# Both heads of a pair in one Toeplitz load: DRAM copies laid out by pair, one run of 1152 numbers per partition

### Which function is being tuned?

```python
# layer 0: a linear layer with a low-rank part from the two best of 8 experts
base = einsum('btd,od->bto', x, W)
logits = einsum('btd,ed->bte', x, Wr) + one_hot(ids) * 5.0
topw, topi = top_k(logits, 2)
gates = sum(one_hot(topi) * softmax(topw)[..., None], axis=-2)
h = einsum('btd,erd->bter', x, A)
x = x + base + 2.0 * einsum('bter,bte,eor->bto', h, gates, B)
# layer 1: a causal convolution over the length, one kernel K[h] of 512 numbers per head
K = 2.0 * einsum('hn,hnl->hl', Ct, exp(dtA[:, :, None] * arange(512))).real
y = irfft(rfft(x, n=1024) * rfft(K, n=1024)[None], n=1024)[..., :512]
y = (y + x * D[:, None]) * (arange(512)[None, :] < length[:, None])[:, None, :]
x = x + y
```

### What was edited?

The 16 copies in DRAM lie by pair of heads: for each pair 16 copies of its two rows of 640 numbers. One DMA per pair reads, for each partition, one run of 1152 numbers (640 + 512): the first head's 512, the 128 zeros ahead of the second head's row as they fall in the shifted run, and the second head's 512. `g` has rows of 640 numbers per head, and the difference that was in `t12` is written into the 128 numbers behind each head's 512, for the first head over what the run brought there.

```diff
+PAIR_RUN = KROW + L
...
-        g = sb("g", [P, SLOTS, 2, L])
-        t12 = sb("t12", [P, SLOTS, 2, P])
+        g = sb("g", [P, SLOTS, 2, KROW])
...
                 rows = kpad[bass.ds(n * BATCH, BATCH)]
-                src = bass.AP(tensor=rows.tensor, offset=rows.offset, ap=[[0, SPREAD], [KROW, BATCH], [1, KROW]])
-                sp.dma_start(shifts[:, bass.ds(n * BATCH, BATCH)], src).then_inc(s_kr, 16)
+                src = bass.AP(tensor=rows.tensor, offset=rows.offset,
+                              ap=[[2 * KROW, BATCH // 2], [0, SPREAD], [1, 2 * KROW]])
+                sp.dma_start(shifts[bass.ds(n * BATCH // 2, BATCH // 2)], src).then_inc(s_kr, 16)
...
-                for h in (2 * q, 2 * q + 1):
-                    ap = shifts[0, h:h + 1, P:KROW]
-                    src = bass.AP(tensor=ap.tensor, offset=ap.offset,
-                                  ap=[[H * KROW - FALL, SPREAD], [-1, FALL], [1, L]])
-                    sp.dma_start(g[:, q % SLOTS, h % 2], src).then_inc(s_g[q % SLOTS], 16)
+                ap = shifts[q, 0, P:P + PAIR_RUN]
+                src = bass.AP(tensor=ap.tensor, offset=ap.offset,
+                              ap=[[2 * KROW - FALL, SPREAD], [-1, FALL], [1, PAIR_RUN]])
+                both_heads = g[:, q % SLOTS].rearrange("p h f -> p (h f)")[:, 0:PAIR_RUN]
+                sp.dma_start(both_heads, src).then_inc(s_g[q % SLOTS], 16)
...
-                dve.wait_ge(s_g[q % SLOTS], 32 * (q // SLOTS + 1))
+                dve.wait_ge(s_g[q % SLOTS], 16 * (q // SLOTS + 1))
...
-                V.tensor_tensor(t12[:, q % SLOTS], g[:, q % SLOTS, :, P:2 * P], g[:, q % SLOTS, :, 2 * P:3 * P],
+                V.tensor_tensor(g[:, q % SLOTS, :, L:KROW], g[:, q % SLOTS, :, P:2 * P], g[:, q % SLOTS, :, 2 * P:3 * P],
                                 ALU.subtract).then_inc(s_t12, 1)
...
-                        T.matmul(acc[c0:c0 + HALF, i, 2], t12[:, slot, i, c0:c0 + HALF], xh[:, 1],
+                        T.matmul(acc[c0:c0 + HALF, i, 2], g[:, slot, i, L + c0:L + c0 + HALF], xh[:, 1],
                                  start=False, stop=False)
...
-    shifts = nc.dram_tensor("shifts", (SPREAD, H, KROW), mybir.dt.float32, kind="Internal").ap()
+    shifts = nc.dram_tensor("shifts", (H // 2, SPREAD, 2 * KROW), mybir.dt.float32, kind="Internal").ap()
```

More of the change, by code:

```diff
@@ L829, in convolve @@
                     q = h0 // 2
-                    pe.wait_ge(s_g[q % SLOTS], 32 * (q // SLOTS + 1))
+                    pe.wait_ge(s_g[q % SLOTS], 16 * (q // SLOTS + 1))
                     if n < FAST:
```

### Where does the old version spend its time?

The page is one execution under the profiler, slowest core; times in us unless marked ns, Lnnn a source line. Parts: engine busy times, 40 slices in busy tenths (PEclk is TensorE's granted clock), DMA queues, the critical chain, the costliest instruction groups (busy, mean ns, idle before and its releaser), DMA issues.

```text
span 116.7 us, 2929 instructions
## 1 busy us (share of the span) xinstructions
PE 111.7 (96%) x1170; PEld 92.9 (80%) x1170; DVE 86.0 (74%) x213; ACT 41.7 (36%) x77; POOL 22.8 (20%) x59
## 2 busy tenths in 40 slices
PE   4999999999999989999999999999999999999991
PEld 4998788888888867888788888877888888888880
DVE  0084847898988899999799971434389989898852
ACT  5044612730860525994206329507201010101100
POOL 4122100210488895300003400003000000000000
PEclk9999999999999999999999999999999999999999
DMA  2899997000000000000006089999165899999944
GB/s 76 160 355 327 432 424 305 13 6 3 0 0 0 3 0 0 3 6 0 0 11 225 6 261 300 293 298 275 26 225 138 278 340 362 370 350 344 392 168 162
DMA packets 10702, 20.23 MB, mean 173 GB/s; under 512 B 2176, under 2 KB 2976, under 8 KB 10272
## 3 DMA queue, kind: packets, MB, share of 16 engines
q1 hardware_dynamic: 10544, 19.98, 52.0%
q10 hardware_dynamic: 144, 0.07, 0.2%
HBM read 15.76 MB, written 5.59 MB: 183 GB/s over the span
## 4 chain that ended last, share of the span: by engine, by line
PE 77%; DVE 17%; issue 2%; ACT 1%; POOL 1%; POOLq 0%; DVEq 0%
PE cv L803 11%; PE bank L753 6%; PE bank L755 6%; PE bank L756 6%; PE cv L805 6%; PE cv L847 5%; PE bank L740 3%; PE bank L743 3%; PE bank L746 3%; PE cv L814 3%; PE cv L811 3%; PE bank L767 3%; PE bank L769 2%; PE bank L768 2%; DVE tmp L452 2%; PE ps_h L714 2%
## 5 line engine op out<-in xcount | busy, mean ns | idle before, releaser
L753 PE MATMUL bank<-x_hi,w_hi 128*128 128x512 f32 x48 | 19.0, 396 | 0.0
L756 PE MATMUL bank<-x_lo,w_hi 128*128 128x512 f32 x48 | 18.7, 390 | 0.0
L755 PE MATMUL bank<-x_hi,w_lo 128*128 128x512 f32 x48 | 18.7, 389 | 0.0
L803 PE MATMUL cv<-x,g 128*64 128x256 f32 x120 | 18.1, 380 | 0.0
L365 ACT ACTIVATE x<-bank 128x512 f32<-128x512 f32 x16 | 9.6, 598 | 15.3 <-PE bank L769 14.1
L459 DVE TENSOR_TENSOR x_lo<-x,x_hi 128x512 fp32r<-128x512 f32 x16 | 12.6, 822 | 2.0 <-ACT x_hi L318 2.0
L302 POOL TENSOR_TENSOR x<-x 128x512 f32<-128x512 f32 x4 | 6.7, 1668 | 31.9 <-ACT x L365 31.9
L805 PEld LDWEIGHTS cv<-x,g 128*64 128x64 f32 x120 | 8.6, 137 | 4.3
L590 DVE COPY_PREDICATED x<-mask,cv 128x512 f32<-128x512 int32 (+1 forms) x16 | 11.4, 718 | 0.5
L805 PE MATMUL cv<-x,g 128*64 128x128 f32 x120 | 11.6, 273 | 0.0
L585 DVE TENSOR_TENSOR cv<-cv,both 128x256 f32<-128x256 f32 x15 | 6.5, 433 | 6.3 <-PE cv L814 6.3
(11 more groups left out here) (185 smaller groups left out, 209.8 us busy)
## 6 DMA issues: line engine op xcount, KB each, us to landing
g<-shifts SPq DMA_DIRECT2D x32, 256.0 KB, 5.7
y<-x SPq DMA_DIRECT2D x15, 256.0 KB, 5.1
x<-xt SPq DMA_DIRECT2D x3, 1024.0 KB, 10.3
shifts<-kpad SPq DMA_DIRECT2D x2, 640.0 KB, 4.0
w_f<-wt SPq DMA_DIRECT2D x4, 256.0 KB, 6.1
x<-xt SPq DMA_DIRECT2D x4, 256.0 KB, 6.5
a_f<-at SPq DMA_DIRECT2D x1, 256.0 KB, 7.5
b_f<-bt SPq DMA_DIRECT2D x1, 256.0 KB, 6.5
```

The source lines that it names most:

```text
L753: T.matmul(bank[o][:], w_hi[:, k, P * o:P * (o + 1)], x_hi[:, t % 2, k], start=(k == 0), stop=False)
L755: T.matmul(bank[o][:], w_lo[:, k, P * o:P * (o + 1)], x_hi[:, t % 2, k], start=False, stop=False)
L756: last = T.matmul(bank[o][:], w_hi[:, k, P * o:P * (o + 1)], x_lo[:, t % 2, k], start=False, stop=False)
L803: T.matmul(acc[c0:c0 + HALF, i], g[:, slot, i, c0:c0 + HALF], xh, start=True, stop=False)
```

### What were the times without the change?

| | |
|---|---|
| time, median of 2 runs | 119.43 us (118.97 to 119.89) |
| profiled execution | 118.51 us, its span 116.7 us |
| PE busy | 111.7 us (96%), x1170 |
| DVE busy | 86.0 us (74%), x213 |
| ACT / POOL busy | 41.7 us (36%) / 22.8 us (20%) |
| DMA packets | 10702, 20.23 MB, mean 173 GB/s |
| g<-shifts | x32, 256.0 KB each, 5.7 us to landing |
| y<-x | x15, 256.0 KB each, 5.1 us to landing |
| shifts<-kpad | x2, 640.0 KB each, 4.0 us to landing |

### Did it help?

The kernel now needs 7.2% more time.

| | before | changed |
|---|---|---|
| time, median | 119.82 us (10 runs, 118.94 to 121.07) | 130.13 us (11 runs, 127.6 to 133.5) |
| profiled execution, its span | 118.51 us, 116.7 us | 127.49 us, 125.7 us |
| ratio to the kernel before | | 1.072, 95% interval 1.0663 to 1.0778 |

The kernel is 7.2% slower.

The account below looks back on a forecast made before the run. The prediction took TensorE to set the time, with the DMA queue and SyncE off the path. Changes on the path summed to 0 us, so 119.43 us stayed, drawn slightly towards the profiled 118.51: 119.2 us, range 118.5 to 120.1.

Parts of the forecast that it names:

- if a packet has a fixed cost, the burst gets shorter; if time goes purely by bytes, it ends some 1.8 us later: First loads of g in the DMA queue: 128 packets of 4.6 KB per pair for 256 of 2 KB; burst 4.6 MB for 4.1.
- the sum: All changes added along the path that sets the time: 0 us, so the 119.43 us stay.
- the queue's changes: SyncE and DMA queue: one DMA per pair for two, about 0.6 us for 1.2; 576 KB per pair for 512.
- The slack: Loads of g: pair 0 issued at 65.56 us, wanted at 78.7; pair 14 under a microsecond before its difference at 108.7.
- Slower by a late refill, VectorE and then TensorE waiting: Queue full from 94 to 110 us: refills' extra 0.5 MB cost 1.4 us, end at 120.8 us; no chance of its own.
- The 0.10 us for a 2 KB packet: First burst before the change: 1547 packets took 97.4% of 16 engines for 10 us.
- the loads issued from 102.95 us: Read as pair 14's, with a median of 5.9 us to landing, just before its difference at 108.7 us.
- TensorE set the beat: From 82 to 110 us TensorE is always busy at full clock, one pair every 2.0 us; no engine waits for Toeplitz blocks.
- the strides of g and the place of the differences: Matmuls, differences, masked copies and last stores keep shapes and counts; only these two change there, priced at zero.

### Why was the prediction wrong?

The forecast was 119.2 us and no difference; the kernel takes 1.072 times the time before (interval 1.0663 to 1.0778). The main cause is the one run of 1152 numbers that each partition reads from the DRAM copies `shifts`. Its long packets moved fewer bytes per microsecond, so the first refill of a slot came too late, and TensorE stood idle for 4.3 us and then ran at half clock. With the pair's layout kept but two loads of 512 numbers in place of the one run the ratio falls from 1.072 to 1.013 (1.0068 to 1.0191). The rest is the copy into that layout, `shifts<-kpad`: with its 16 copies outermost as well, the ratio is 1.002 (0.9956 to 1.0084).

- **Step "if a packet has a fixed cost, the burst gets shorter; if time goes purely by bytes, it ends some 1.8 us later": failed, and it was the main one.** The burst is the loads of pairs 0 to 7. From 70 to 80 us the DMA engines were full in both kernels, but a 2 KB packet took 0.114 us and a 4.6 KB packet 0.308, so the queue moved 246 GB/s instead of 297. I took the rate per byte as constant or rising with length. Here it fell, and the burst, from its first issue to the landing of the small stores queued behind it, took 22.7 us instead of 18.3. At the rate of the kernel before, the 12.5% more bytes explain at most 18.3 x 0.125 = 2.3 of these 4.4 us; the other half is the lower rate. One run of 1024 numbers, with no byte more than before, took 0.278 us a packet, against 0.23 to 0.25 for two packets of 2 KB.
- **The copy in DRAM was left out of the sum.** I called the queue's changes one load for two and more bytes. But the copy's outermost dimension went from 16 copies to 8 pairs, and its trace shows 8 semaphore packets where it had 16: half the DMA engines. The two copies took 5.7 and 5.8 us instead of 4.0; with the dimensions turned they took 3.9 us each.
- **The slack was looked up in the wrong place.** I checked pair 0, with some 13 us, and pair 14, with under one. The pair that broke was 8, the first refill. In the kernel before, its two loads were issued at 88.2 and 88.8 us and landed 3.9 and 4.8 us later, so by 93.6 us, and its difference came at 96.7: 3.1 us of slack. In front of pair 8 stand, one after the other, the first copy, the burst, the small stores of the second half's kernels that queue behind the burst, and the second copy. The first copy's 1.4 us, the burst's 4.4 and the second copy's 1.8 are, but for rounding, the 7.7 us by which pair 8 was issued later (95.91 against 88.20 us). Its data landed at 101.5 us, 4.9 us after its difference was due.
- **Slower by a late refill, VectorE and then TensorE waiting, was the strongest rival and right in its kind; its place, its reason and its size were wrong.** It had pair 14 wait, for the refills' own bytes in the queue from 94 to 110 us, and priced that at 1.4 us and 120.8 us in all. TensorE waited 4.3 us for pair 8 alone, because of what stood in front of it, and later waits cost 1.5 us.
- **A term was missing: the clock.** TensorE's last matmul before the wait ended at 97.4 us, and from 100.4 to 107.3 us the granted clock stood at half. Matmuls ran again from 101.7 us, and four that took 0.43 us took 0.85: some 2.8 us lost. The wait, the clock and the later waits are 8.6 of the 9.0 us by which the span grew.
- **Two readings were off, with little effect.** The 0.10 us for a 2 KB packet divides by 1547 packets, but 165 of these are the semaphores' (the row of the trace: `under 512 B 165, under 2 KB 165, under 8 KB 1547`). Without them it is 0.974 x 160 / 1382 = 0.113 us. And the loads issued from 102.95 us are the eighth refill's, so pair 15's; pair 14's were issued at 101.1 and 101.6 us and the second landed 6.6 us later, at 108.2, half a microsecond ahead of its difference at 108.7.
- **What held:** TensorE set the beat as long as the blocks came in time, and the strides of g and the place of the differences cost nothing that the time shows: with both still changed, two loads and the copy on 16 engines gave the ratio of 1.002.

Why a long packet from the copies is dear stays open. Its shift alone isn't it (without it 0.313 us a packet), nor the distance between copies (80 KB instead of 5 KB: 0.32), nor that 8 partitions of a load read almost the same bytes (8 different pairs: 0.314). With the same run read from rows of the input a packet took 0.195 us and the kernel 0.989 of the time before (0.9807 to 0.997), but there the tensor, the shift and the shared bytes changed together. A run with neither shift nor shared bytes from the copies wasn't tried, so it isn't shown that the tensor is what counts, and if it is, not whether by its place or because it was written a moment ago.

### What carries over to other kernels?

Before merging short reads into a long one, compute us per packet from a stretch in which the queue is full, and from the very tensor that will be read: packets of 4.6 KB took 0.308 us from the DRAM copies here and 0.195 us from rows of the input. When a DMA's dimensions are reordered, count its semaphore packets in the trace: here they fell from 16 to 8 as the copy went from 4.0 to 5.8 us. And where transfers are off the path, look for the slack at the one that waits for the most others in the same queue, here the first refill, and not at the first or the last.

### What did the runs show of the hardware?

- Reads of a DRAM tensor that the kernel itself had written ran at 237 to 246 GB/s in packets of 4.1 and 4.6 KB, at 253 in packets of 2.3 KB and at 265 to 297 in packets of 2 KB. Reads of an input in packets of 4.6 KB ran at 368 GB/s over the same 10 us, and the kernel with them took 0.989 of the time before, in spite of its 12.5% more bytes and its copies on 8 engines.
- Small stores of 8 KB each, issued at 78.6 us behind a queue of loads, had landed 11 us later (89.7 us); with a burst of the kernel before it was 5 us (78.8 to 83.8).
- A copy of 640 KB within DRAM, in 128 packets of 5 KB, took 5.7 and 5.8 us with its 8 pairs outermost and 8 semaphore packets, and 3.9 us with its 16 copies outermost and 16 semaphore packets.
- In the changed kernel the clock fell during one wait of 4.3 us. With the copy on 16 engines TensorE's waits from 96 us on added up to more (5.2 us), but in seven pieces of at most 1.2 us, and the granted clock stayed full.
